# The features between the two layers at the front of SBUF, the split weights behind them

**Profiler page.** The page is one execution under the profiler, slowest core; times in us unless marked ns, Lnnn a source line. Parts: engine busy times, 40 slices in busy tenths (PEclk is TensorE's granted clock), DMA queues, the critical chain, the costliest instruction groups (busy, mean ns, idle before and its releaser), DMA issues.

```text
span 414.2 us, 7026 instructions
## 1 busy us (share of the span) xinstructions
PE 394.9 (95%) x2244; PEld 283.1 (68%) x2244; DVE 252.7 (61%) x953; ACT 221.7 (54%) x677; POOL 167.7 (40%) x172
## 2 busy tenths in 40 slices
PE   8489998999999999999999999999999999999995
PEld 3355555576766868677676867677686867888884
DVE  5898889998799673765837373775726323222121
ACT  2788888959677260957746260956756201333000
POOL 4668984744955272452727072451704000000000
PEclk9889999999999999999999999999999999999999
DMA  6995000389570211446460210356460000782001
GB/s 178 338 366 163 2 3 0 104 305 408 171 278 2 71 45 59 159 157 200 151 206 2 68 48 25 107 169 208 130 228 0 25 27 25 248 298 89 27 25 51
DMA packets 28211, 53.50 MB, mean 129 GB/s; under 512 B 3088, under 2 KB 13456, under 8 KB 28048
## 3 DMA queue, kind: packets, MB, share of 16 engines
q1 hardware_dynamic: 27456, 52.97, 38.2%
q10 hardware_dynamic: 720, 0.10, 0.1%
HBM read 40.48 MB, written 12.58 MB: 128 GB/s over the span
## 4 chain that ended last, share of the span: by engine, by line
PE 61%; ACT 11%; POOL 11%; DVE 8%; issue 5%; DMA 3%; SPq 0%; POOLq 0%; ACTq 0%; DVEq 0%
PE bank L947 29%; PE bank L927 18%; PE bank L890 5%; ACT probs L451 4%; PE bank L844 4%; POOL probs L373 3%; ACT L485 2%; POOL probs_odd L373 2%; DVE w_split L662 2%; ACT probs L448 2%; PE bank L878 2%; DMA ctx_ring<-in_ctx 2%; POOL qk_sin L364 2%; POOL qk_cos L361 1%; PE bank L862 1%
## 5 line engine op out<-in xcount | busy, mean ns | idle before, releaser
L947 PE MATMUL bank<-w_split,hidden 128*128 128x512 f32 x512 | 129.3, 405 | 0.0
L947 PEld LDWEIGHTS bank<-w_split,hidden 128*128 128x128 f32 x512 | 94.5, 188 | 28.7 <-issue 8.1
L927 PE MATMUL bank<-x_t,w_ring 128*128 128x512 f32 x384 | 93.1, 397 | 0.4
L927 PEld LDWEIGHTS bank<-x_t,w_ring 128*128 128x128 f32 x384 | 71.2, 188 | 21.5 <-issue 5.3
L481 ACT ACTIVATE hidden<-bank,bias 128x512 f16<-128x512 f32 x64 | 43.9, 686 | 60.9 <-PE bank L927 55.5
L451 ACT ACTIVATE probs<-probs,minus_max 128x128 f32<-128x128 f32 x176 | 67.9, 388 | 13.7 <-DVE minus_max L590 13.7
L373 POOL TENSOR_TENSOR probs<-probs,inv_sum 128x512 f32<-128x512 f32 x54 | 61.3, 1156 | 30.1 <-DVE inv_sum L613 30.1
L685 DVE CAST hidden<-hidden 128x512 fp32r<-128x512 f16 x64 | 33.9, 536 | 49.5 <-ACT hidden L481 49.5
L890 PE MATMUL bank<-w_out,mixed_t 128*128 128x512 f32 x128 | 58.5, 599 | 4.3 <-DVE mixed_t L636 4.1
L361 POOL TENSOR_TENSOR qk_cos<-qk_normed,rope_cos 128x640 f32<-128x640 f32 x15 | 23.3, 1553 | 89.2 <-DVE qk_normed L579 89.2
L590 DVE CUSTOM_DVE_ANT_0 probs<-bank,causal 128x128 f32<-128x128 f32 x224 | 49.1, 284 | 8.5 <-PE bank L862 8.5
(11 more groups left out here) (76 smaller groups left out, 455.5 us busy)
## 6 DMA issues: line engine op xcount, KB each, us to landing
w_ring<-w_split_out SPq DMA_DIRECT2D x48, 512.0 KB, 4.2
w_raw<-in_w_t SPq DMA_DIRECT2D x32, 256.0 KB, 5.1
w_split_out<-w_split SPq DMA_DIRECT2D x16, 512.0 KB, 5.4
x_ring<-in_x SPq DMA_DIRECT2D x16, 256.0 KB, 3.3
out<-x_ring SPq DMA_DIRECT2D x16, 256.0 KB, 2.0
ctx_ring<-in_ctx SPq DMA_DIRECT2D x16, 64.0 KB, 3.4
w_out<-in_w_out_t SPq DMA_DIRECT2D x1, 1024.0 KB, 7.9
norm_w<-in_q_norm_w SPq DMA_DIRECT2D x1, 256.0 KB, 3.5
```

Of the source, the lines that this page charges most:

```text
L927: last = nc.tensor.matmul(ps_ffn[f % 2][:, :], halves[:, cols], x_t[:, k, :], start=(k == 0 and half == 0), stop=(k == KC - 1 and half == 1))
L947: last = nc.tensor.matmul(ps_ffn[t % 2][:, :], hidden[:, f, t * P:(t + 1) * P], w_split[:, f, half * D:(half + 1) * D], start=(f == 0 and ...
```

**Old kernel.**

- time, median of 3 runs (lowest, highest): 416.44 us (415.73, 416.47)
- the profiled execution: its time, its span: 416.25 us, 414.2 us
- busy: PE / weight loads / DVE / ACT / POOL: 394.9 / 283.1 / 252.7 / 221.7 / 167.7 us
- second product (L947): matmuls, busy: 512, 129.3 us
- first product (L927): matmuls, busy: 512, 93.1 + 31.7 us

**Computes.**

```python
x = x + tanh(g_xattn) * attention(layernorm(x), ctx, ctx)      # 16 heads over 4 key/value heads, fp32
X = layernorm(x).astype(float16)                               # [2048 tokens, 512]
D = gelu(X.astype(float32) @ W0.T + bias0).astype(float16)     # W0 [2048, 512]
E = (D.astype(float32) @ W1.T + bias1).astype(float16)         # W1 [512, 2048]
x = x + tanh(g_ffn) * E
```

**Change tried.** The declarations of `hidden` and of `probs_odd`, which shares its place, move from the end of the SBUF declarations to the front. `hidden` then begins where `w_split` began, and each tile between moves up by the 32 KB of `hidden`. No instruction, shape or wait differs.

```diff
@@ -116,6 +116,10 @@
         def sb(name, shape, dt=FP32):
             return stack.enter_context(nc.sbuf_tensor(name, shape, dt))
 
+
+        with nc.sbuf_tensor("probs_odd", [P, HEADS * P], FP32) as probs_odd:
+            pass
+        hidden = sb("hidden", [P, FC, TOKENS], FP32R)
 
         with nc.sbuf_tensor("w_raw", [P, FC, 2 * D], FP32) as w_raw:
             pass
@@ -164,11 +168,6 @@
         gates = sb("gates", [P, 2])
         tanh_gates = sb("tanh_gates", [P, 2])
         table_slots = sb("table_slots", [P, 2 * SEQS + 2])
-
-
-        with nc.sbuf_tensor("probs_odd", [P, HEADS * P], FP32) as probs_odd:
-            pass
-        hidden = sb("hidden", [P, FC, TOKENS], FP32R)
 
         w0_chunks = w0_t.rearrange("(k p) (f j) -> f p k j", p=P, j=P)
```

**After the run.** The kernel now needs 0.54% less time.

| | before | after |
|---|---|---|
| time, median of 6 runs (lowest, highest) | 416.43 us (415.73, 416.62) | 413.81 us (413.5, 414.8) |
| ratio, 95% interval | | 0.9946 (0.9934 to 0.9959) |
| span of the profiled execution | 414.2 us | 411.6 us |
| busy: PE / DVE / ACT | 394.9 / 252.7 / 221.7 us | 390.8 / 252.3 / 221.8 us |
| second product: 512 matmuls, busy | 129.3 us | 126.7 us |

The kernel became 0.54% faster, 2.6 us.

A forecast was written before the change was run, and what follows sets the result against it. The prediction took TensorE to bound the kernel, PE being busy 394.9 of 414.2 us. Only addresses move, so every term was zero and the sum 0 us, giving 416.3 us, range 412.6 to 417.8, drawn out towards the gain.

The forecast's parts named there:

- likeliest case: Whole kernel: terms sum to 0 us, so 416.3 us; within 0.2% given 0.52, faster 0.28, slower 0.20.
- TensorE sets the end: End of the chain of waits: products take 29.05 and 30.00 us back to back, only 1.5 us of DVE follow.
- every term is zero unless the time of an operation depends on where its operand lies: Whole kernel: only addresses move, no instruction, wait or transfer changes, so the sum is 0 us.
- Two groups of rows: Evidence against address dependence: probability-tile operations 279, 389, 273 against 282, 388, 273 ns; feature-buffer weight loads 186 to 192 ns.
- the right clue: Second product 234 ns a matmul, first 227; feature buffer's place may cause it, at most 3.7 us gain, small chance.
- 32 matmuls to a bank, against the first's 8: Second against first product: accumulating 32 matmuls to a bank rather than 8 rather argues for the opposite order of rates.
- bringing the features near the split weights: Second product: nearby TensorE operands add another 7 ns to each of 512 matmuls, 420.1 us; slower given 0.20.

**Why the prediction was right in its range and wrong in its likeliest case.**

**The cause.** The change made the distance between the second product's two TensorE operands a multiple of 512 bytes. Before, the feature buffer (weights) began 173,920 bytes behind the split weights (moving operand), 160 short of a multiple of 512; after the change it begins 32,768 bytes ahead of them. With that, one matmul of the second product takes 29.03/128 = 226.8 ns in the last stretch of 128, which nothing interrupts, in place of 30.00/128 = 234.4. All 512 of them are on TensorE's path: their busy time falls from 129.3 to 126.7 us, the span from 414.2 to 411.6, the time from 416.43 to 413.81. Moving to the front did nothing by itself: in the old order, with 160 unused bytes ahead of the feature buffer, so that the distance is 340 x 512, the kernel took 414.11 us and the last 128 matmuls 29.03; in the new order, with the buffer moved by 32 bytes against all other tiles, it took 416.56 us and 29.87. When all tiles moved by these 32 bytes together, it took 414.06 us and 29.03. The first product follows the same rule. By the declarations, its weights (in `w_split` or `w0_ring`) and its moving operand `x_t` lie a multiple of 512 bytes apart before and after the change, and its matmuls are 227 ns apart in both; with the split weights alone moved by 32 bytes, the first group's were 234 ns apart.

**That TensorE sets the end, so that a cost of each matmul of the second product counts in full: right.** A busy time of the second product shorter by 2.6 us made the span shorter by 2.6 us, though the other engines had the same instructions for the same time (DVE 252.7 and 252.3 us, ACT 221.7 and 221.8).

**That every term is zero unless the time of an operation depends on where its operand lies, and so no change as the likeliest case (416.3 us): the step that failed.** The exception held for TensorE: 7.6 ns for each matmul of the last stretch, 2.6 us in all. Two groups of rows were weighed as evidence against it that could not show it. One compared the maximum, the exponential and the transposition on the two probability tiles. These say nothing of matmuls at the second product's form, and their times stayed alike (a transposition 273 ns on either tile) also where the front gave them another place. The other was the duration of a weight load, 186 to 192 ns. It stays 186 to 192 ns in every run, at 234 ns a matmul as at 227: the cost shows in the spacing of the matmuls and not in the length of a load.

**That the second product's 234 ns against the first's 227, at the same shape, may come from the feature buffer's place, worth 3.7 us at most: the right clue, with a term too large.** Two products of one shape, both without gaps, at two rates: that was the whole result, and the clue was counted at a small chance. The prediction held that the second product's 32 matmuls to a bank, against the first's 8, should rather make it the faster one; with both distances a multiple of 512 the two run alike, 29.03 and 29.01 us for 128, so that difference counts for nothing here. That 413.81 us lies in the range (412.6 to 417.8) is owed to this clue, which drew the range out towards the gain. The 3.7 us is also rounded unevenly: 512 x 7 ns is 3.6, and the unrounded stretches, 0.95/128 = 7.4 ns, give 3.8. The measured gain is 2.6 us, because the rate of the long last stretch does not hold in short pieces. In the first three groups the second product comes in pieces of 8, 16 and 24 between pieces of attention, and these gained 0.01 to 0.03, 0.08 and 0.14 us, so 1 to 6 ns for one matmul; only the 128 at the end gained 7.6. The two rates part only from about the eighth matmul of a piece on: in the pieces of 24 the second to seventh spacings average 232.8 ns before and 231.2 after, the later ones 234.1 and 226.7. Over all 512 matmuls the gain was 2.6/512 = 5.1 ns for one.

**That bringing the features near the split weights could add another 7 ns to each matmul (420.1 us): wrong, though it looked at the right pair.** Where the two operands lie to one another does count, but not by near or far. With the two next to each other the rate was 226.8 or 233.4 ns, with some 174,000 bytes between their starts 226.8 to 234.4, by the remainder of the distance within 512.

**Alignment of one operand, the first guess after the result, fell too.** In the old order, with 32 or 96 unused bytes ahead of the feature buffer, it starts at a multiple of 64, and the second product ran at 232.5 or 229.1 ns; in the new order the split weights moved by 32 bytes cost as much as the feature buffer moved by 32 bytes, 233.4 ns in both. And the first group's first product, which has the split weights as its weight operand, went from 389 to 396 ns in the median when they alone moved, and came back to 389 when all tiles moved together.

**What stays open.** Why the distance counts is not shown. That the reads of the next weights and of the running moving operand collide in SBUF is one reading of it; no run took the concurrent weight load away. A step of 512 bytes is enough, since the four tiles of tokens lie 512 bytes apart and run at the same rate; 128 is not, since a remainder of -128 ran at 232.5 ns; 256 was not tried. What distances other than 0, -32, -64, -128 and -160 cost was not tried either, and these five costs follow no order that the runs explain.

**What to carry to other kernels.**

Where TensorE is the limit and two matmul stretches of the same shape run without gaps at different rates, look at where their operands lie: compare the starts of the weight tile and of the moving tile, here by the remainder of their distance within 512 bytes. Long stretches gain most; here pieces of 8 matmuls gained almost nothing. A few small tiles declared ahead of a large one are enough to shift it (here 160 bytes made up for them), so a pad, and no new order, may be the whole remedy. A result that comes from moving a declaration is tested by moving it back and shifting it by a few bytes, before a story is told of its place.

**What the runs showed of the hardware.**

In this kernel TensorE's rate at 128x512 fp32r matmuls with a weight load for each depends on the distance of the two operands in SBUF: 226.8 ns at 0 within 512 bytes, 229.1 at -64, 232.5 at -128, 233.4 at -32, 234.4 at -160, with each weight load 186 to 192 ns long in all cases and the granted clock at 1.00, its level of 2.4 GHz, in the last stretch of every run. The table by stretch for the last second product, first after the change (columns: stretch and its us, busy us of PE, PEld, DVE, ACT and POOL with counts, granted clock, DMA share, GB/s):

```profile
378.30:407.30 29.00, 29.00 (x128) 23.66 (x127) 4.76 (x7) 0.69 (x1) 0.00 (x0) 1.00 0.07 28
```

and before:

```profile
380.00:410.00 30.00, 29.90 (x128) 23.72 (x126) 4.82 (x8) 0.64 (x1) 0.00 (x0) 1.00 0.07 27
```

The clock is 1.00 in both and the other engines and the DMA do the same, so neither explains the 1 us.

The Trainium skill, page "TensorE: Matmul & The Clock Gate", section "Step-by-step: what each phase is for", states that TensorE has two independent read ports of SBUF, and that "Loading the next tile's weights doesn't steal SBUF read bandwidth from the running matmul." Here up to 7.6 ns of 226.8, or 3.4%, hang on how the two operands lie to one another. If the two reads are what meets, that differs from the page, and the measurement decides; no run here isolated the reads.
